# The last stores of an adaLN block: first half on ScalarE's queue, second half as two parts of 64 partitions on two queues

**Profiler page.** One profiled execution on the slowest core, in us unless ns is written; L12 is line 12 of the kernel. 1 busy time (PEld: TensorE's weight loads), 2 busy tenths in 40 slices (PEclk: granted clock), 3 DMA queues, 4 the chain that ended last, 5 costly groups with the idle time before them and its releaser, 6 DMA issues.

```text
span 73.4 us, 1448 instructions; the slowest of 8 cores (72.7 to 73.4 us)
## 1 busy us (share of the span) xinstructions
PE 66.7 (91%) x357; PEld 55.6 (76%) x357; DVE 57.8 (79%) x125; ACT 52.2 (71%) x81; POOL 13.1 (18%) x24
## 2 busy tenths in 40 slices
PE   0999989999989998999999999999999999999910
PEld 0996863598979797987888788788788788789900
DVE  0029797987489848979983989979999997999870
ACT  1610336896995998997999996999999996991000
POOL 3003701406363999000000000000000000000000
PEclk9999999999999999999999999999999999999998
DMA  0499999999920000699219979400000000000012
GB/s 0 136 273 227 262 295 346 333 328 337 328 121 9 4 0 0 179 284 337 76 25 198 220 192 356 157 0 0 0 0 0 0 13 0 0 0 0 0 49 94
DMA packets 3911, 9.50 MB, mean 129 GB/s; under 512 B 440, under 2 KB 952, under 8 KB 3904
## 3 DMA queue, kind: packets, MB, share of 16 engines
q1 hardware_dynamic: 3328, 7.58, 35.6%
q0 software_dynamic: 432, 1.57, 7.2%
q10 hardware_dynamic: 144, 0.26, 0.9%
HBM read 9.14 MB, written 0.28 MB: 128 GB/s over the span
## 4 chain that ended last, share of the span: by engine, by line
PE 76%; DVE 7%; ACT 7%; issue 5%; POOL 1%; DVEq 0%; ACTq 0%; POOLq 0%
PE ps L434 9%; PE ps L435 9%; PE ps L436 9%; PE ps L386 9%; PE ps L390 9%; PE ps L387 8%; PE ps L282 6%; PE ps L319 5%; PE ps L286 4%; DVE splo L772 3%; PE ps L337 3%; ACT L480 2%; PE ps L296 2%; ACT sphi L551 1%; DVE msk L891 1%
## 5 line engine op out<-in xcount | busy, mean ns | idle before, releaser
L540 ACT ACTIVATE gel<-ps,late_sb 128x512 f32<-128x512 f32 (+1 forms) x36 | 21.4, 637 | 1.6 <-PE ps L390 1.5
L772 DVE TENSOR_TENSOR splo<-gel,sphi 128x1024 fp32r<-128x1024 f32 x16 | 19.6, 1227 | 3.7 <-ACT sphi L551 3.5
L551 ACT ACTIVATE sphi<-gel 128x1024 fp32r<-128x1024 f32 x14 | 14.8, 1062 | 1.7
L434 PE MATMUL ps<-sphi,wlo 128*128 128x512 f32 (+1 forms) x40 | 14.0, 349 | 0.1
L435 PE MATMUL ps<-splo,whi 128*128 128x512 f32 (+1 forms) x40 | 13.9, 348 | 0.0
L436 PE MATMUL ps<-sphi,whi 128*128 128x512 f32 (+1 forms) x40 | 13.9, 346 | 0.0
L386 PE MATMUL ps<-h2hi,wlo 128*128 128x512 f32 (+1 forms) x34 | 12.9, 383 | 0.6 <-ACT h2hi L531 0.4
L387 PE MATMUL ps<-h2hi,whi 128*128 128x512 f32 (+1 forms) x34 | 12.3, 367 | 0.0
L390 PE MATMUL ps<-h2lo,whi 128*128 128x512 f32 (+1 forms) x34 | 11.7, 372 | 0.0
L434 PEld LDWEIGHTS ps<-sphi,wlo 128*128 128x128 f32 x40 | 7.5, 189 | 1.4 <-issue 0.3
L435 PEld LDWEIGHTS ps<-splo,whi 128*128 128x128 f32 x40 | 7.6, 189 | 1.1
(11 more groups left out here) (109 smaller groups left out, 84.5 us busy)
## 6 DMA issues: line engine op xcount, KB each, us to landing
wraw<-w SPq DMA_DIRECT2D x8, 512.0 KB, 11.5
gbc<-gates SPq DMA_DIRECT2D x8, 256.0 KB, 7.2
whi<-w POOLq DMA_DIRECT2D x3, 512.0 KB, 7.1
late_sb<-late SPq DMA_DIRECT2D x1, 284.0 KB, 6.2
x_sb<-x ACTq DMA_DIRECT2D x1, 256.0 KB, 4.1
k_sb<-k SPq DMA_DIRECT2D x1, 256.0 KB, 5.0
late_sb<-late SPq DMA_DIRECT2D x1, 256.0 KB, 5.2
out<-outT SPq DMA_DIRECT2D x2, 128.0 KB, 1.7
```

The costliest lines, as they stand in the source:

```text
L434: pe.matmul(to[:, c], lo, sphi[:, e % 2, j, c], start=(j == 0), stop=False)
L540: act.activation(gel[:, e % 2, j, c], (ps_early[j] if e == 1 and j < 2 else ps_u[j])[:, c], ACT.Gelu, bias=b1c[:, n:n + 1]).then_inc(s["ge ...
L551: act.activation(split_part(sphi, e, part), split_part(gel, e, part), ACT.Copy).then_inc(s["sp_hi_act"], 1)
L772: dve.tensor_tensor(split_part(splo, e, part), split_part(gel, e, part), split_part(sphi, e, part).bitcast(F32), ALU.subtract).then_inc(s[ ...
```

**Old kernel.**

- time, median of 3 runs: 75.05 us (75.03 to 75.37)
- profiled execution, its own time: 75.21 us
- its span, slowest core (core 7): 73.4 us (other cores 72.7 to 73.2)
- TensorE busy: 66.7 us, 91% of the span
- VectorE busy: 57.8 us, 79%
- ScalarE busy: 52.2 us, 71%
- result stores, issue to landing (median): 1.7 us

**Reference program.**

```python
h = _layernorm(x) * (1 + ca) + sa
x = x + ga * attention(h, k, v, scale)
h = _layernorm(x) * (1 + cb) + sb
logits = h @ Wr + br                       # 8 experts, top 2 kept
weights = softmax(where(logits >= second_largest, logits, -inf))
expert_out[e] = gelu(h @ W1[e] + b1[e]) @ W2[e] + b2[e]
x = x + gb * sum_e(weights[:, e] * expert_out[e])
```

**Patch.** SyncE's queue stored both halves. Now ScalarE's queue stores the first half; of the second half, SyncE's queue stores partitions 0 to 63 and ScalarE's queue partitions 64 to 127. SyncE waits for all three stores.

```diff
@@ SyncE
-                for i in range(2):
-                    sp.wait_ge(s["outT_done"], i + 1)
-                    sp.dma_start(out[:, half(i)], outT[:, half(i)]).then_inc(s["out_done"], 16)
-                sp.wait_ge(s["out_done"], 32)
+                sp.wait_ge(s["outT_done"], 2)
+                sp.dma_start(out[0:P // 2, half(1)], outT[0:P // 2, half(1)]).then_inc(s["out_done"], 16)
+                sp.wait_ge(s["out_done"], 48)
@@ ScalarE, behind its last expert
+                act.wait_ge(s["outT_done"], 1)
+                act.dma_start(out[:, half(0)], outT[:, half(0)]).then_inc(s["out_done"], 16)
+                act.wait_ge(s["outT_done"], 2)
+                act.dma_start(out[P // 2:P, half(1)], outT[P // 2:P, half(1)]).then_inc(s["out_done"], 16)
```

**Effect.** Change in run time: +0.74%.

The changed kernel is slower. The ratio of its time to that of the kernel before is 1.0074, with a 95% interval of 1.0052 to 1.0095; on 75.05 us that is 0.56 us more (0.0074 x 75.05). Its median over all runs is 75.84 us, the profiled execution took 75.58 us, and its span is 73.8 us. The ratio leaves out disturbed runs, which the median holds.

A forecast was written before the change was run, and what follows sets the result against it. The prediction took the chain from VectorE's last addition to the last store's landing as the bound. A shorter transfer was to save 0.15 us: 75.05 - 0.15 = 74.9 us, between 74.55 and 75.3 us.

The forecast's parts named there:

- Everything up to the last addition stays as it is: Before the end of VectorE's last addition at 71.30 us: no change; only about 1.8 us of issue and landing can change.
- The first store's move to ScalarE's queue alone gives nothing: First half's store: ScalarE is idle by then, but SyncE's queue was free for the second store in time, so no gain.
- The issue stays, each queue needs its own 0.34 us: After the last addition: each queue needs 0.34 us to issue its part of the second half, and both wait for that addition.
- Two queues side by side may halve the transfer: Last 128 KB, moving at 151 to 177 GB/s with DMA engines half busy: two queues may halve the wait's size-dependent part.
- The part of the wait that depends on size: SyncE's wait for the last landing, 1.4 us: 0 to 0.5 us depends on size; the saving is 0 to 0.25 us.
- The way named to the other side: End of kernel: ScalarE's part behind its own first store, three completions awaited, start 0.34 us later: 75.4 us; slower by over 0.5%: 0.12.

**Why the prediction was wrong.**

The main cause: a store of 64 partitions is dearer than one of 128, and this is on the path that sets the end. Its issue takes 0.52 to 0.59 us instead of 0.34, its data start 1.1 to 1.2 us after the issue's start instead of 0.8, and partitions 0 to 63 alone move at 205 GB/s in a step with the DMA engines 0.88 busy, where the store of 128 partitions moved at 317 GB/s in one with them 0.90 busy. With the same two stores at the same moment on the same two queues, but cut by tokens so that each has 128 partitions, the kernel was 0.27% slower than before (0.12 to 0.42%) instead of 0.74% (0.52 to 0.95%): about 0.35 of the 0.56 us go to the form. A single store of 64 KB showed the same: as 64 partitions it took 0.39 us more than as 128 partitions by half the tokens. The other 0.20 us are the cost of ending on two stores instead of one, which the cut by tokens still has.

The forecast was 74.9 us, between 74.55 and 75.3, and within half a per cent of the kernel before; the time was 0.74% above it, 75.6 us. Point by point:

- Everything up to the last addition stays as it is: right. The issue starts 0.07 to 0.08 us after VectorE's addition in both kernels.
- The first store's move to ScalarE's queue alone gives nothing: right. With the second half put back as one store on SyncE's queue, the kernel took 0.9991 of the time before (0.9961 to 1.0020).
- The issue stays, each queue needs its own 0.34 us: wrong, and the larger miss. The 0.34 us belonged to a store of 128 partitions, and the forecast carried it over to a form that no row of the profile had. It was 0.52 and 0.55 us, and the data of the first part started 0.3 us later after the issue. The two queues do not lengthen each other's issues: with both parts on SyncE's queue, one behind the other, they took 0.53 and 0.59 us with nobody else issuing, and two simultaneous stores of 128 partitions took 0.34 and 0.37.
- Two queues side by side may halve the transfer, as the DMA engines are half busy: wrong. The half came from stretches of 0.4 us that also held idle time ahead of the data and their thin end. In steps of 0.1 us the engines are 0.8 to 1.1 busy in the middle of the store, at 277 to 389 GB/s. The cut by tokens on two queues moved the data no faster: they ended 1.41 to 1.45 us after the issue, and those of the one store before 1.35 to 1.39 us. The Trainium skill, in "DMA: Bandwidth & Descriptors", section "Issuing engines are not separate DMA queues", says that DMAs started by different engines run on the same 16 DMA engines, and that a second issuer saves only the time to initiate. This case agrees on the first: the cut by tokens gained nothing. On the second it points the same way: the two parts of 64 partitions cost 1.0074 on two queues and 1.0116 one behind the other on one, though these intervals overlap. The Trainium skill also advises, on the same page under "Rules for kernel authors", against two transfers of disjoint partition halves and for one transfer of 128 partitions; the measured ratios, 1.0074 for the halves and 0.9991 for the one, bear it out.
- The part of the wait that depends on size is 0 to 0.5 us, and halving it saves 0 to 0.25 us: about right as a size, but it was not there to be had. Leaving half the bytes of the last store out altogether, as 128 partitions by half the tokens, saved 0.29 us (0.9962, 0.9946 to 0.9978). With the other half on the second queue, the kernel was at 1.0027: the saving was lost again, and 0.20 us with it.
- The way named to the other side, a start on ScalarE's side later by one more issue of 0.34 us because its part stands behind its own first store, 75.4 us: near in size, by another mechanism. ScalarE's issue starts 0.01 to 0.02 us after SyncE's, so it did not stand behind the first store. But its data did start late: 0.3 us behind those of SyncE's part on all eight cores, and 0.15 us behind when each part had 128 partitions. The forecast gave slower by over 0.5% a chance of 0.12, and its sum had no term for a late start. That 0.3 and 0.34 are so near is luck, as the lag was 0.15 us where the issues took 0.34 and 0.37.

Not settled is why the 64-partition form costs more to issue and to move; the runs show that it is issued more slowly on either queue, alone or beside another, and that partitions 0 to 63 alone move more slowly, and not what in the hardware makes it so. Nor is it known why the second of two stores issued together begins to move later, or where the 0.20 us for two stores by tokens come from: on cores 0 to 3 SyncE's wait for the last landing was 1.8 to 1.9 us, on cores 4 to 7 1.5 to 1.6, against 1.4 to 1.7 before, and the second issue, the shorter rows of 512 B or the later of two completions may have a part in it.

**What to carry to other kernels.**

Before a last transfer is split over two queues, look at the DMA engines' busy share in steps shorter than the transfer itself: here they were about full while it moved, the second queue had nothing to give, and the average over 0.4 us hid that. Take an issue time only from a row of the same form. At the end of a kernel one store of 128 partitions was the best form tried here for all the data; if a split is needed, cut along the free dimension and keep the 128 partitions.

**What the runs showed of the hardware that was not expected.**

- A store with half the partitions and half the bytes is issued more slowly: 0.52 to 0.59 us for 64 partitions by 1 KB, against 0.34 us on SyncE's queue and 0.34 to 0.37 us on ScalarE's for 128 partitions by 1 KB or by 512 B.
- The data rate depends on the form too. In steps of 0.1 us with the DMA engines 0.88 to 0.94 busy, partitions 0 to 63 by 1 KB, moving alone, went at 195 to 205 GB/s, 128 partitions by 512 B at 282 to 287 GB/s and 128 partitions by 1 KB at 317 GB/s. Where both parts of 64 partitions moved at once, a step with 0.96 had 297 GB/s.
- Of two stores issued within 0.02 us on two queues, the second one's data began later than the first one's: by 0.3 us for two of 64 partitions by 1 KB, and by 0.15 us for two of 128 partitions by 512 B.
- A 16 KB store of 8 partitions beside the last one cost 0.33 us (1.0044, 1.0023 to 1.0064). Its own issue took 0.49 to 0.54 us there, on ScalarE's queue, and 0.35 us in the middle of the kernel before, on SyncE's queue.
